# A graph layer on one core: the key pair product takes its first operand from PSUM, block 0's queries move into the first pass, and 48 edge columns instead of 64 go through one-hot products

## The edit

1. The keys are no longer normalised before the pair product. ScalarE copies the raw keys twice over into SBUF (`kdup`), and VectorE multiplies that copy by the raw keys, which it reads in PSUM. The inverse squared norm goes into a scaled copy of the values (`vr`). The normalised keys are still formed, once instead of twice, for the small moments.
2. Block 0's queries, and one row of bias for the hidden layer, are computed in tiles 15 to 23 of the first pass instead of after it; the order of the work between the passes changes with it.
3. 48 instead of 64 columns take the one-hot way, so 368 columns in 92 groups take the indirect DMAs. 30 groups instead of 31 come before the rounds, and the rest spreads over 54 rounds instead of 51.
4. The bias of two tiles is one matmul in the query projections and output projections.
5. The first addresses are made ready after 2 groups of compares, with the bias work between, where it was after 4.

```diff
-    ND = 64
+    ND = 48
...
-        FIRST = before1(T) + 2
+        FIRST = before1(T) + 1
...
-            return FIRST + min(NGR - FIRST, -(-(NGR - FIRST) * R // (NR - 5)))
+            return FIRST + min(NGR - FIRST, -(-(NGR - FIRST) * R // (NR - 2)))
...
-                if g % (CH // G4) == 0:
-                    pool.wait_ge(addr_ready, g // (CH // G4) + 1)
+                if g == 2 or g % (CH // G4) == 0:
+                    pool.wait_ge(addr_ready, addr_chunks(g))
...
             def values(t):
...
                 act.wait_ge(kv_ps, t + 1)
+                wait(act, phi_ready, t - 1)
+                act.activation(kdup[:, t % 2, :, :].rearrange("p h (a d) -> p h a d", a=2),
+                               bank(BK[t % 2], P, 0, C).rearrange("p (h d) -> p h d", h=H).unsqueeze(2)
+                               .to_broadcast([P, H, 2, D]), ACT.Copy).then_inc(kdup_ready, 1)
...
-            def moments(t):
...
+            def pair_moments(t):
+                u = t % 2
+                pe.wait_ge(vr_ready, t + 1)
+                pe.wait_ge(phi_ready, t + 1)
+                for g in range(HG):
+                    for h in range(4):
+                        mm(ps[D * h:D * (h + 1), BM[g] * BANK:(BM[g] + 1) * BANK], lhsT=vr[:, u, 4 * g + h, :],
+                           rhs=phi[:, u, 4 * g + h, :, :].rearrange("p o d -> p (o d)"), start=False, stop=False, skip_group_check=True)
...
             for t in range(T):
+                pair_moments(t)
                 keys_values(t + 2)
                 xT_of(t + 3)
                 for g in pass1_groups(t):
                     dedup(g)
-                moments(t)
...
+                if t == 16:
+                    pe.wait_ge(brow_read, 1)
+                    q_project(0, 0)
+                if t == 19:
+                    pe.wait_ge(qn_ready, 1)
+                    q_project(0, 1)
+                if t == 22:
+                    q_transpose(0, 0)
+                if t == 23:
+                    pe.wait_ge(qT_ready, 1)
+                    q_transpose(0, 1)
+                small_moments(t)
...
+                mm(bank(B1, P, 0, (t1 - t0) * C), lhsT=ones3[:, :], rhs=bias3[:, 0, :].unsqueeze(1).to_broadcast([3, t1 - t0, C]),
+                   start=False, stop=True, skip_group_check=True).then_inc(q_ps, 1)
...
+            pairs(0)
+            for g in range(before1(T), FIRST):
+                dedup(g)
...
+            direct(0)
+            pe.wait_ge(low_ready, HG)
+            q_gram(0, 0)
...
+                v.tensor_tensor(vr[:, u, :, :], vn[:, t % 3, :, :], heads(r2[:, u, :], D), ALU.mult).then_inc(vr_ready, 1)
 
             def k_pairs(t):
                 u = t % 2
-                v.wait_ge(units_ready, t + 1)
-                v.tensor_tensor(phi[:, u], kd[:, u, :, D + 1:2 * D + 1].unsqueeze(2).to_broadcast([P, H, OFF, D]),
-                                turned(kd[:, u, :, D + 1:KW], 1, H, KW), ALU.mult).then_inc(phi_ready, 1)
...
+                v.wait_ge(kdup_ready, t + 1)
+                v.tensor_tensor(phi[:, u], heads(bank(BK[u], P, 0, C), None).unsqueeze(2).to_broadcast([P, H, OFF, D]),
+                                turned(kdup[:, u, :, :], 1, H, 2 * D), ALU.mult).then_inc(phi_ready, 1)
+
+            def k_unit(t):
+                u = t % 2
+                v.wait_ge(kroot_ready, t + 1)
+                wait(v, m_added, t - 1)
+                v.tensor_tensor(kd[:, u, :, D + 1:SM], heads(bank(BK[u], P, 0, C), None), heads(rr[:, u, :], D), ALU.mult).then_inc(kn_ready, 1)
```

More of the change, by code:

```diff
@@ L62, in gps_layer @@
     RPB = HG * QC
+    ALONE = 14
     NR = NB * RPB
@@ L151, in gps_layer @@
         nm = sb("nm", [P, 16])
-        r2 = sb("r2", [P, 2, 16])
-        rr = sb("rr", [P, 2, 16])
+        r2 = sb("r2", [P, 2, H])
+        rr = sb("rr", [P, 2, H])
+        r2q = sb("r2q", [P, 2, 16])
+        rrq = sb("rrq", [P, 2, 16])
         rq = sb("rq", [P, 16])
@@ L201, in gps_layer @@
         r1_off[0] = at_ph
-        kd = carve([P, 2, H, KW])
+        kd = carve([P, 2, H, SM])
+        kdup = carve([P, 2, H, 2 * D])
         vn = carve([P, 3, H, D])
+        vr = carve([P, 2, H, D])
         xn = carve([P, 2, C])
-        ksq = carve([P, 2, C])
         assert r1_off[0] <= at_q
@@ L271, in gps_layer @@
         phi = r2t[0:P, :].rearrange("p (u h o d) -> p u h o d", u=2, h=H, o=OFF)
[L272 to L275, removed]
+        o_ = 2 * NW - ND * 3 * EA // 2
+        parts3 = r2t[:, o_:2 * NW].bitcast(bf16).rearrange("p (j s f) -> p j s f", j=ND, s=3)
+        rd = r2t[:, 0:HG * BW].rearrange("p (g n) -> p g n", g=HG)
+        attnT = r2t[:, HG * BW:2 * HG * BW].rearrange("p (g n) -> p g n", g=HG)
+        assert 2 * HG * BW <= o_ and 2 * NW - DW * 3 * EA // 2 >= NW
         mcopy = r1[:, at_ph:at_ph + HG * QC * 128].rearrange("p (g n) -> p g n", g=HG)
@@ L288, in gps_layer @@
         src_loaded = sem("src_loaded")
-        x_loaded = [sem(f"x_loaded{c}") for c in range(T // XC)]
+        node_rows = [sem(f"node_rows{c}") for c in range(T // XC)]
         b_loaded = sem("b_loaded")
@@ L330, in gps_layer @@
         kv_ps = sem("kv_ps")
+        kdup_ready = sem("kdup_ready")
+        ksq_ready = sem("ksq_ready")
+        kinv_ready = sem("kinv_ready")
+        kroot_ready = sem("kroot_ready")
+        vr_ready = sem("vr_ready")
+        kn_ready = sem("kn_ready")
         vn_ready = sem("vn_ready")
@@ L342, in gps_layer @@
         q_ps = sem("q_ps")
+        qsq_ready = sem("qsq_ready")
+        inverses_ready = sem("inverses_ready")
+        qroot_ready = sem("qroot_ready")
+        qn_ready = sem("qn_ready")
         qT_ps = sem("qT_ps")
@@ L455, in dedup_bank, with addr_chunks @@
         def dedup_bank(g):
-            return B0 if g >= before1(T) or g % 2 == 0 else B1
+            return B0 if g >= before1(ALONE) or g % 2 == 0 else B1
+        def addr_chunks(g):
+            return g // (CH // G4) + 2 if g >= 2 else 1
         def width(b):
@@ L720, in _ @@
             for a, z in PARTS:
-                load(x_res[a:z, 0:XC, :], xv[a:z, 0:XC, :], x_loaded[0])
+                load(x_res[a:z, 0:XC, :], xv[a:z, 0:XC, :], node_rows[0])
             load(wqkv[:, :, :], WqkvT.rearrange("(k p) n -> p k n", p=128), wqkv_loaded)
+            act.wait_ge(consts, 2)
+            act.activation(rr[0:1, 0, 0:1], zeros[0:1, 0:1], ACT.Sqrt)
             act.wait_ge(bias_ready, 1)
@@ new lines, in k_squares, with q_square, q_root @@
+                act.activation(kd[:, t % 2, :, 0:D], kd[:, t % 2, :, D + 1:SM], ACT.Square).then_inc(kn2_ready, 1)
+            def q_square(b, k):
+                t0, t1 = pair_of(b, k)
+                act.wait_ge(q_ps, NP * b + k + 1)
+                act.activation(sqs[:, 0:(t1 - t0) * C], bank(B1, P, 0, (t1 - t0) * C), ACT.Square).then_inc(qsq_ready, 1)
+            def q_root(b, k):
+                act.wait_ge(inverses_ready, (NP + 1) * b + k + 1)
+                act.activation(rrq[:, k, :], r2q[:, k, :], ACT.Sqrt).then_inc(qroot_ready, 1)
@@ new lines, in qT_copy, with load_stage @@
+            def qT_copy(b, g):
+                n = width(b)
+                act.wait_ge(qT_ps, HG * b + g + 1)
+                act.activation(qnT[:, b % 2, g, 0:n], bank(B1, 128, 0, n), ACT.Copy).then_inc(qT_ready, 1)
+            def load_stage(k):
+                if k >= DCH:
+                    return
+                wait(act, rests_ready, 2 * (k - 1))
+                act.dma_start(dstage[:, k % 2], edge_attr.rearrange("(p j) f -> p j f", p=128)[:, ETS + k * DW:ETS + (k + 1) * DW, :]
+                              ).then_inc(stage_loaded[k % 2], 16)
@@ new lines, in slots, with split_hi, split_mid @@
+            def slots(k):
+                return slice((DCH - 1 - k) * DW, (DCH - k) * DW)
+            def split_hi(k):
+                if k >= DCH:
+                    return
+                act.wait_ge(stage_loaded[k % 2], 16 * (k // 2 + 1))
+                act.activation(parts3[:, slots(k), 0, :], dstage[:, k % 2], ACT.Copy).then_inc(parts_ready, 1)
+            def split_mid(k):
+                if k >= DCH:
+                    return
+                act.wait_ge(rests_ready, 2 * k + 1)
+                act.activation(parts3[:, slots(k), 1, :], dstage[:, k % 2], ACT.Copy).then_inc(parts_ready, 1)
@@ L809, in _ @@
             k_root(0)
+            xn_of(3)
             xT_copy(2)
             x_sums(1)
+            x_squares(1)
             for t in range(T):
                 k_squares(t)
+                k_root(t + 1)
+                xn_of(t + 4)
+                if t % XC == 3 and t + 7 < T:
+                    x_sums((t + 7) // XC)
+                if t % XC == 4 and t + 6 < T:
+                    x_squares((t + 6) // XC)
                 values(t + 2)
-                xn_of(t + 3)
-                k_root(t + 1)
+                xT_copy(t + 3)
                 for g in pass1_groups(t):
                     sums_copy(g)
[L820 to L824, removed]
+                if t in (16, 19):
```

(186 more changed lines are left out.)

163 lines of the change are left out of this document (47 added, 116 removed).

## The program it belongs to

```python
xn = _layernorm(x)
# edge part of the graph network
sums = segment_sum(edge_attr, src, num_segments=n)
counts = segment_sum(ones(edges), src, num_segments=n)
edge_attr_agg = sums / maximum(counts, 1.0)[:, None]
h = relu(concatenate([xn, edge_attr_agg, u[0]]) @ W1 + b1); gnn = h @ W2 + b2
# attention: H = 8 heads of D = 32, N = 3125
q, k, v = split(xn @ Wqkv.T + bqkv)
qn = normalize(q) * (scale * temperature); kn = normalize(k) * scale
vN = concatenate([1, v]) / N
kv_mod = einsum('hni,hnj,hne->hije', kn, kn, vN)      # pairs of key features
kv = einsum('hnd,hne->hde', kn, vN); vsum = sum_n(vN)
y = 0.5 * einsum('hni,hnj,hije->hne', qn, qn, kv_mod) + scale**2 * einsum('hnd,hde->hne', qn, kv) + scale**4 * vsum
mix = (y[..., 1:] / y[..., :1]) @ Wproj.T + bproj
x = x + gnn + mix
x = x + experts(_layernorm(x))                          # top 2 of 8 experts
```

## Where the time went without the edit

| what | value |
|---|---|
| median of three runs | 1130.0 us |
| profiled execution | 1125.59 us |
| its span | 1123.8 us |
| TensorE busy | 913.3 us (81%) |
| GpSimd busy | 769.0 us (68%) |
| VectorE busy | 652.6 us (58%) |
| ScalarE busy | 404.0 us (36%) |
| chain that ended last | TensorE 61%, GpSimd 17% |

### Profiler output for the unedited kernel

The page is one execution under the profiler, slowest core; times in us unless marked ns, Lnnn a source line. Parts: engine busy times, 40 slices in busy tenths (PEclk is TensorE's granted clock), DMA queues, the critical chain, the costliest instruction groups (busy, mean ns, idle before and its releaser), DMA issues.

```text
span 1123.8 us, 19787 instructions
## 1 busy us (share of the span) xinstructions
PE 913.3 (81%) x6514; PEld 555.0 (49%) x6514; DVE 652.6 (58%) x2150; ACT 404.0 (36%) x1062; POOL 769.0 (68%) x495
## 2 busy tenths in 40 slices
PE   4787666766799999999999999999699773499950
PEld 3333222233444544444544556554588662499940
DVE  3698475874556636545555565645777546355525
ACT  1633323211245423433334333443045331266630
POOL 2898888998888888878777788887031336744430
PEclk7798689886789999999999999999589866799985
DMA  9644364243465645555454555536562223344449
GB/s 293 130 92 95 35 119 68 32 71 55 60 107 105 112 64 79 79 99 74 72 76 84 91 93 96 90 30 105 159 205 85 84 81 113 101 128 132 130 116 278
DMA packets 141977, 115.71 MB, mean 103 GB/s; under 512 B 104655, under 2 KB 127763, under 8 KB 141238
## 3 DMA queue, kind: packets, MB, share of 16 engines
q0 software_dynamic: 55776, 27.30, 22.8%
q1 hardware_dynamic: 78804, 72.20, 22.2%
q10 hardware_dynamic: 7298, 14.95, 4.3%
HBM read 72.07 MB, written 43.41 MB: 103 GB/s over the span
## 4 chain that ended last, share of the span: by engine, by line
PE 61%; POOL 17%; issue 8%; DVE 6%; DMA 5%; ACT 1%; another core or an unknown queue 1%; SPq 1%; ACTq 1%; POOLq 0%; DVEq 0%
POOL edge_sums L674 16%; PE ps L1280 12%; PE ps L1088 5%; PE ps L1472 4%; PE ps L1483 4%; PE ps L1231 4%; PE ps L1267 4%; PE ps L1217 4%; PE ps L1401 3%; PE ps L1258 2%; PE ps L1116 2%; DMA r2t<-expert_outputs 2%; DMA edge_sums<-sums,addr 2%; PE ps L1391 1%; DMA srow<-in_src_row 1%
## 5 line engine op out<-in xcount | busy, mean ns | idle before, releaser
L674 POOL DMA_INDIRECT edge_sums<-sums,addr x352 | 635.2, 1805 | 142.4 <-issue 102.4
L1680 DVE TENSOR_SCALAR oh<-node,dsrc 128x500 bf16<-128x500 int16 (+1 forms) x448 | 134.8, 364 | 93.6 <-PE ps L1280 83.9
L1280 PE MATMUL ps<-oh,r2t 128*64 128x500 bf16 (+1 forms) x1344 | 147.7, 362 | 0.0
L856 ACT ACTIVATE r<-ps 128x500 f32<-128x500 f32 (+1 forms) x224 | 103.5, 550 | 82.4 <-PE ps L1217 82.0
L1116 PE MATMUL ps<-wqkv,r 128*125 128x512 f32 (+1 forms) x200 | 89.4, 574 | 40.1 <-ACT r L768 36.3
L1088 PE MATMUL ps<-edges,same 128*128 128x65 f32 x704 | 103.4, 295 | 15.6 <-ACT sums L732 12.2
L1088 PEld LDWEIGHTS ps<-edges,same 128*128 128x128 f32 x704 | 94.2, 208 | 36.8 <-issue 32.9
L1592 DVE TENSOR_TENSOR r2t<-r 125x4096 f32<-125x4096 f32 x25 | 109.4, 4376 | 0.0
L732 ACT ACTIVATE sums<-ps 128x260 f32<-128x260 f32 x88 | 34.1, 390 | 208.2 <-PE ps L1088 118.5
L1280 PEld LDWEIGHTS ps<-oh,r2t 128*64 128x64 bf16 x1344 | 69.5, 111 | 78.6 <-issue 41.5
L1527 DVE SCALAR_TENSOR_TENSOR same<-srow,src_f,below 128x128 f32<-128x128 int32 x352 | 101.0, 344 | 9.8 <-DMA srow<-in_src_row 9.1
(11 more groups left out here) (278 smaller groups left out, 1368.6 us busy)
## 6 DMA issues: line engine op xcount, KB each, us to landing
srow<-in_src_row SPq DMA_DIRECT2D x44, 512.0 KB
edges<-in_edge_attr SPq DMA_DIRECT2D x22, 512.0 KB
r<-routed_rows SPq DMA_DIRECT2D x56, 129.0 KB
r<-hpre_rows SPq DMA_DIRECT2D x12, 500.0 KB
edge_sums<-sums,addr POOLq DMA_INDIRECT x352
edge_sums<-r SPq DMA_DIRECT2D x4, 1040.0 KB, 15.1
r2t<-in_ew SPq DMA_DIRECT2D x4, 1024.0 KB, 11.1
hpre_rows<-r ACTq DMA_DIRECT2D x16, 250.0 KB
```

Of the source, the lines that this page charges most:

```text
L674: pool.indirect_dma_start(out=tables[k], out_offset=bass.IndirectOffsetOnAxis(ap=addr[:, j:j + 1], axis=0), in_=sums[:, j % OR, :], in_off ...
L856: act.activation(phT[:, R % 2, h, 0:n], bank(BP[h], 128, 0, n), ACT.Square).then_inc(pair_squares, 1)
L1280: m = mm(ps[EA * a:EA * (a + 1), BD * BANK:BD * BANK + n], lhsT=parts3[:, 2 * w + a, s, :], rhs=oh[:, (2 * i + a) % OHS, 0:n], start=(w == ...
L1680: v.tensor_scalar(oh[:, (2 * i + a) % OHS, 0:nt * P].rearrange("p (t n) -> p t n", t=nt), node16[:, 0:nt, :], dsrc[:, 2 * w + a:2 * w + a ...
```

## A guess before measuring

GpSimd's indirect DMAs were taken as the bound: 368 x 1.85 = 683 us after a start at about 30 us, plus some starving, ending 50 to 60 us earlier, with perhaps 5 us at the tables; 1072 us, range 1052 to 1096 us.

## Timing with the edit

New time over old: 0.9585, so faster.

The changed kernel took 1080.37 us (median of 9 runs, 1075.7 to 1085.14) against 1126.13 us for the kernel before (10 runs): a ratio of 0.9585, 95% interval 0.9559 to 0.9611. It is faster by 4.1%, and the time lies in the range that was forecast. The profiled execution took 1075.43 us with a span of 1073.7 us.

What follows compares the result with a forecast made beforehand.

Steps and rivals of the forecast that it cites:

- the stretch goes and takes about 75 us off GpSimd: First pass: indirect DMAs no longer lengthened by the pair product, some 3 us in each of 25 tiles, 75 us for GpSimd.
- the first pass gives back 50 us of that and the transition 10 us: First pass nearer 50 us shorter, as VectorE and TensorE limit next; early queries shorten the transition by some 10 us.
- The 8 us a tile: First pass: VectorE and TensorE become the next limits once GpSimd is freed, at about 8 us a tile.
- GpSimd alone paces the second pass, TensorE's saving stays off the path: Second pass: 62 GpSimd groups of 7.4 us make 460 us; about 37 us off TensorE stays mostly off the path.
- GpSimd ends 50 to 60 us earlier: End of GpSimd's indirect DMAs: 683 us of work after a start at about 30 us, ending 50 to 60 us earlier.
- the starving: First pass and transition: some GpSimd waiting for work, added to its 683 us floor; given no size of its own.
- 5 us at the loading of the tables: End of second pass: TensorE's last products no longer compete with the tables' loading, perhaps 5 us.
- The rival: Pair product: one PSUM operand doesn't free GpSimd, 30 us of added columns outweigh the rest, about 1145 us; slower given 0.05.

## Afterwards

### Why the prediction was right

**The main cause.** The gain is the pair product's one operand in PSUM, which leaves GpSimd free. With that operand alone put back into SBUF the changed kernel took 1134.4 us, slower than before (ratio 1.0063); with that operand alone moved, to a constant tile in a PSUM bank that the joined edge sums gave up, the kernel before took 1076.6 us (ratio 0.9563), and the whole change gives 0.9585. The mean of GpSimd's indirect DMAs says how: 1805 ns before, 1564 ns after, 1568 ns with the operand alone, 1783 ns with it put back. The product's own length, 4.37 to 4.42 us, doesn't change, so it isn't VectorE that got faster. The other engines gain because ScalarE hardly waits any more for GpSimd to free a place in the ring of sums, and so copies TensorE's inputs in time. That wait was 89.6 us in the whole run before, 18.3 us after, 3.3 us with the operand alone, 179.0 us with it put back.

The Trainium skill, SBUF — State Buffer, section "Who interferes with whom", states that a VectorE instruction with two inputs in SBUF contends with a GpSimd instruction that reads SBUF, and that one with at most one such input, outside its two-port modes, doesn't. The trace agrees: 4.73 us beside a product with two SBUF inputs, 1.55 us beside one with a PSUM input. The same section reports a probe in which a `tensor_tensor` did not hold up DMAs issued by GpSimd; these indirect DMAs, which take their addresses and rows from SBUF, were held, and the measurement decides.

**Step: the stretch goes and takes about 75 us off GpSimd.** Right; it was 85 us (352 x 0.241 us). In the kernel before each of the 25 products held up one indirect DMA, by 3.4 us on average, where the prediction took 3.

**Step: the first pass gives back 50 us of that and the transition 10 us.** The sum was nearly right and the parts weren't. The rounds, counted from TensorE's first pair of queries, start 52 us earlier (256.4 instead of 308.5 us). But the last pair product starts only 27 us earlier (242.7 instead of 269.7 us), and the time from its end to the rounds shrinks by 25 us (34.4 to 9.3 us), where block 0's queries are now ready. With the operand alone, in the old order, the last product starts at 222.3 us and the rounds at 255.6 us, the same. So, as far as these traces show, the early queries and the bias row moved work from the transition into the first pass, and the start of the rounds gained nothing by it. The 8 us a tile that the prediction gave VectorE and TensorE don't follow from its rows (79 of 120 us over some 11.5 tiles are 6.9 us); the 8.1 us that came out on average are the usual 7.0 us and a few slow tiles, so this figure was right by luck. Of the 20.4 us by which the last product starts later than with the operand alone, 6.9 us are there at the first product (48.1 against 41.2 us), and most of the rest is in two tiles: the step from product to product, mostly 7.0 us in the changed kernel, is 14.7 us where the hidden layer's bias row is computed and 11.2 us at the first query projection. The chain of waits in the changed kernel (start, length, what) shows the first of these:

```profile
172.15 3.10 PE ps L1157 x4
...
177.16 0.61 PE ps L1218
...
177.87 0.10 DVE w1a L1691
...
178.59 4.44 DVE r2t L1637
```

The product before the one at 178.59 had started at 163.94. VectorE waited 6.8 us for the bias row (L1218), which TensorE reached only behind the moments, the keys (L1157) and the edge columns of that tile, and it takes up the next product only when it has added that row (L1691).

**Step: GpSimd alone paces the second pass, TensorE's saving stays off the path.** Right in who paces, too low in the time, incomplete in why. The forecast was 460 us for 62 groups; from the start of the rounds to the end of GpSimd's last indirect DMA it took 492 us, against 474 us before. GpSimd had 256 DMAs left at that point and not 248 (246 before), and waited 12 us for addresses. TensorE's rounds took 455 us instead of 476 us, and this wasn't used there. But with 64 one-hot columns in the changed kernel the time is the same (1078.4 us): TensorE is then busy for 149 of 150 us and GpSimd waits. With the operand alone TensorE sets the end (73% of its chain of waits, GpSimd 0%; 48% and 15% with the whole change), so the rest of the change eased one limit and tightened the other. Columns moved between two engines that are both full buy nothing. In the kernel before, going from 64 to 48 columns alone cost 0.4%.

**Step: GpSimd ends 50 to 60 us earlier.** This was too much: its last indirect DMA ended 34 us earlier (748.5 instead of 782.7 us). The term that was mis-sized is the starving. The prediction set 683 us of work after a start at 30 us; to end 50 to 60 us earlier, GpSimd could then starve for only 10 to 20 us. GpSimd started at 17.4 us and then waited 52 us beyond the gaps between its DMAs. Against the kernel before it was busy 59.6 us less, but its gaps grew by 1.2 us and its other waits by 24.2 us (from 40.0 to 64.2 us). Waits for addresses from VectorE alone rose from 10.6 to 41.8 us: 14.0 us are one wait from 50 us on, 10.9 us are one that ends at 196.0 us, behind the two slow tiles above, 4.3 us lie elsewhere in the first pass and 12.7 us in the rounds. Addresses are made ready for four groups at a time, and GpSimd now outruns the pass that makes them.

**Step: 5 us at the loading of the tables.** This was too little, and it made up for part of the last: from GpSimd's last indirect DMA to the hidden layer's start it took 33.9 us before and 19.2 us after, 14.7 us less. TensorE's counting and last projections are over when the tables come. In the sum 34.2 + 14.7 = 48.9 us, where I had 50 to 60 and 5. The second error made up for about half of the first, by luck and not by reasoning, and the forecast of 1072 us was 8 us too low.

**The rival** (PSUM doesn't free GpSimd, the added columns cost 30 us, 1145 us) is what the kernel does with the operand put back: 1134 us. Its mechanism didn't happen. Its price was too high, since in the kernel before the 16 columns alone cost only 4 us (1131.7 against 1127.6 us): part of the 30 us filled GpSimd's idle time and part was taken back when the counting left the path.

What stays open: whether the early queries would pay if they were placed elsewhere in the first pass. The changed kernel with the queries in the old place wasn't run; that they gain nothing is read from the two traces.

### What to carry to other kernels

When one engine's instruction has two clusters of duration, lay its timeline beside the others' and look at what was running when the long ones began; here the fix was to move one operand of another engine's instruction, at no cost in its own time. Before moving work from a full engine to another, see whether the other is full too: here 16 columns either way were worth nothing, or cost 0.4%. A change of five parts should be taken apart: one part was worth the whole gain, and the rest together took 0.6% when it stood alone.

### What the runs showed of the hardware that was not expected

An indirect DMA of GpSimd isn't slowed in proportion to the overlap with a two-input SBUF product. If it begins inside the product it ends 1.42 us after the product's end, however long that is: with the operand put back into SBUF, two of them took 4.73 us and 5.67 us for that reason, having begun 1.05 us and 0.17 us into products of 4.4 us. One that began 0.81 us before a product took 1.55 us as always. In the kernel before it is so at all 25 products: one DMA began inside each and ended 1.42 to 1.44 us after its end, and those already running when a product began took 1.55 to 1.61 us. So a product holds up at most one, and by an amount that depends on where in the product it begins.
